# A sigmoid moved from VectorE's reciprocal to two ScalarE passes, and a new order of the first loads

## The edit

The sigmoid 1/(1+exp(-v)) is computed as exp(-ln(1+exp(-v))): ScalarE follows its exponentials with a Ln pass with a bias of 1 and an Exp pass with a scale of -1, over all blocks of a group at once, and VectorE's add and reciprocal are gone. VectorE's stage 5 now waits for the sigmoid itself. All four loads of x are issued back to back on SyncE's queue, and the three loads of weights are issued by ScalarE, ahead of its table load.

```diff
--- before.py
+++ after.py
@@ -64,10 +64,10 @@
 
 V = {n: i + 1 for i, n in enumerate(
     ["rden0", "rden1", "em0", "y0", "em1", "y1", "q1", "lift", "one_q", "re", "quot", "root", "u", "m", "w",
-     "ryn", "f", "one_x", "sig", "ssq", "ns", "re2", "quot2", "root2", "rn", "ren", "hsum", "diff", "F", "col0",
+     "ryn", "f", "ssq", "ns", "re2", "quot2", "root2", "rn", "ren", "hsum", "diff", "F", "col0",
      "o0", "o1"])}
 A = {n: i + 1 for i, n in enumerate(
-    ["acc0", "acc1", "e0", "e1", "q0", "ln1", "exp1", "ln_w", "ex", "ssq0", "ln2", "exp2", "exp_n"])}
+    ["acc0", "acc1", "e0", "e1", "q0", "ln1", "exp1", "ln_w", "ex", "ln_x", "sig", "ssq0", "ln2", "exp2", "exp_n"])}
 NV, NA = len(V), len(A)
 STAGES = range(10)
 PHASES = range(9)
@@ -268,12 +268,7 @@
                 G = slice(g * GB, (g + 1) * GB)
                 eng.dma_start(xs[:, G, :], x_blocks[:, G, :]).then_inc(x_in[g], 16)
 
-            load_x(0)
-            eng.dma_start(wa[:, :], w_att).then_inc(att_in, 16)
-            eng.dma_start(a2s[:, :], a2).then_inc(att_in, 16)
-            eng.wait_ge(zero_done, 1)
-            eng.dma_start(wg[1:P, 1:P], w_gcn).then_inc(gcn_in, 16)
-            for g in range(1, XG):
+            for g in range(XG):
                 load_x(g)
 
 
@@ -421,11 +416,7 @@
                                               in1=s["ryn"], op0=ALU.mult, op1=ALU.mult))
             if 5 in stages:
 
-                eng.wait_ge(ta, ab + A["ex"])
-                step(eng.tensor_scalar(out=yo, in0=yo, scalar1=1.0, scalar2=None, op0=ALU.add))
-                own("one_x")
-                step(eng.reciprocal(sigo, yo))
-                own("sig")
+                eng.wait_ge(ta, ab + A["sig"])
                 square_sums(sigo, "ssq", halves_of[1] if lean else range(n))
             if 6 in stages:
                 eng.wait_ge(ta, ab + A["ssq0"])
@@ -507,9 +498,13 @@
                 eng.wait_ge(td, vb + V["f"])
                 for b in range(n):
                     ins = eng.activation(yo[:, b, :], yo[:, b, :], ACT.Exp, scale=s["f"][:, b:b + 1])
-                step(ins, 1 if lean else 2)
+                step(ins)
+                eng.wait_ge(ta, ab + A["ex"])
+                step(eng.activation(yo, yo, ACT.Ln, bias=1.0))
+                eng.wait_ge(ta, ab + A["ln_x"])
+                step(eng.activation(sigo, yo, ACT.Exp, scale=-1.0), 1 if lean else 2)
             if 6 in phases and lean:
-                eng.wait_ge(td, vb + V["sig"])
+                eng.wait_ge(ta, ab + A["sig"])
                 step(square_sums(sigo, "ssq", halves_of[0]))
             if 7 in phases:
                 eng.wait_ge(td, vb + V["ns"])
@@ -840,6 +835,10 @@
                 ins.then_inc(sqH_done, 1)
 
             U = QN
+            eng.dma_start(wa[:, :], w_att).then_inc(att_in, 16)
+            eng.dma_start(a2s[:, :], a2).then_inc(att_in, 16)
+            eng.wait_ge(zero_done, 1)
+            eng.dma_start(wg[1:P, 1:P], w_gcn).then_inc(gcn_in, 16)
             eng.preload_act_table_set("natural_log_exp_and_others")
             def copy_zT(u):
                 B = slice(u * QB, (u + 1) * QB)
```

## What the kernel has to compute

```python
h = jnp.maximum(_layernorm(x, axis=-1), 0.0)
...                                         # log map, product with W_gcn, exp map
h = h_in @ W_att
e = h @ a_att[:F_] + (h @ a_att[F_:]).T
att = jnp.where(adj > 0, e, MASK_FILL)
att = jax.nn.softmax(att, axis=1)
h_prime = att @ h
emb = jax.nn.elu(h_prime)
emb = proj(emb, c)
out = expmap0(jax.nn.sigmoid(logmap0(emb, c)), c)
...
x = x + out
```

## The kernel as it stood

| | before |
|---|---|
| time, median of 3 runs (lowest to highest) | 220.85 us (220.82 to 222.0) |
| the profiled execution: its time, its span | 219.2 us, 217.4 us |
| VectorE busy, share of the span | 173.3 us, 80% |
| TensorE matmuls busy, share of the span | 153.0 us, 70% |
| ScalarE busy, share of the span | 75.2 us, 35% |
| VectorE reciprocal of the sigmoid (L427), six times | 26.5 us |
| adjacency transfers, share of the 16 DMA engines' span | 33.56 MB, 77.1% |

### Its profile

One profiled execution on the slowest core, in us unless ns is written; L12 is line 12 of the kernel. 1 busy time (PEld: TensorE's weight loads), 2 busy tenths in 40 slices (PEclk: granted clock), 3 DMA queues, 4 the chain that ended last, 5 costly groups with the idle time before them and its releaser, 6 DMA issues.

```text
span 217.4 us, 2828 instructions
## 1 busy us (share of the span) xinstructions
PE 153.0 (70%) x799; PEld 89.2 (41%) x810; DVE 173.3 (80%) x674; ACT 75.2 (35%) x302; POOL 47.8 (22%) x75
## 2 busy tenths in 40 slices
PE   0688500289999999999999999898608665846200
PEld 0477500145655656444464444453204443634100
DVE  0889998699984315989999899988994999895563
ACT  2336861196000026442128503265223333211320
POOL 2990000068861200330376500000000000000000
PEclk9999965559999999999999999999967859695555
DMA  4999999999999999999999999999999000004400
GB/s 118 301 216 214 213 216 213 213 214 214 211 214 215 213 211 216 214 212 213 215 216 210 215 216 210 214 216 212 213 215 200 11 3 0 0 0 188 176 0 27
DMA packets 11089, 38.07 MB, mean 175 GB/s; under 512 B 1472, under 2 KB 1856, under 8 KB 11072
## 3 DMA queue, kind: packets, MB, share of 16 engines
q0 software_dynamic: 9216, 33.56, 77.1%
q1 hardware_dynamic: 1856, 4.33, 5.7%
HBM read 69.34 MB, written 2.10 MB: 329 GB/s over the span
## 4 chain that ended last, share of the span: by engine, by line
DVE 44%; PE 37%; ACT 6%; DMA 5%; issue 4%; SPq 2%; DVEq 0%
PE acc L989 31%; DVE masks L748 9%; DVE y L427 9%; DMA xs<-in_x_dram 5%; DVE masks L614 3%; PE Z L530 3%; DVE y L387 3%; PE spare L976 3%; ACT y L509 3%; DVE xs L369 2%; DVE z L647 2%; SPq L269 1%; DVE E L359 1%; DVE E L383 1%; DVE masks L582 1%
## 5 line engine op out<-in xcount | busy, mean ns | idle before, releaser
L989 PE MATMUL acc<-masks,split 128*128 128x512 bf16 (+1 forms) x565 | 124.5, 377 | 23.3 <-DVE masks L748 22.8
L989 PEld LDWEIGHTS acc<-masks,split 128*128 128x128 f16 x576 | 59.0, 106 | 80.2 <-DVE masks L748 27.0
L748 DVE TENSOR_SCALAR masks<-raw,w_bf 128x1024 bf16<-128x1024 bf16 (+2 forms) x192 | 63.1, 389 | 7.2 <-PE acc L989 7.1
L544 POOL DMA_DIRECT2D raw<-in_adj_t_dram x64 | 46.6, 751 | 75.8 <-DVE masks L748 68.6
L427 DVE RECIPROCAL y<-y 128x1024 f32<-128x1024 f32 (+2 forms) x6 | 26.5, 4420 | 0.2
L476 ACT ACTIVATE E<-y 128x127 f32<-128x127 f32 x46 | 13.6, 297 | 32.0 <-DVE y L427 27.4
L589 DVE BATCH_NORM_STATS2 masks<-xs 128x6 f32<-128x128 f32 x32 | 6.6, 278 | 6.3 <-DMA xs<-in_x_dram 6.3
L488 ACT ACTIVATE E<-Z,s_rden 128x128 f32<-128x128 f32 x32 | 8.9, 379 | 7.0 <-DVE s_rden L377 7.0
L976 PEld LDWEIGHTS spare<-c_gr,H 128*128 128x128 f32 x64 | 10.2, 200 | 2.5 <-issue 0.3
L483 ACT ACTIVATE accS<-acc,hmean 128x512 f32<-128x512 f32 (+2 forms) x12 | 5.9, 542 | 15.0 <-PE acc L989 14.9
L509 ACT ACTIVATE y<-y,s_f 128x128 f32<-128x128 f32 x32 | 10.0, 389 | 2.4 <-DVE s_f L420 2.4
(11 more groups left out here) (129 smaller groups left out, 131.2 us busy)
## 6 DMA issues: line engine op xcount, KB each, us to landing
raw<-in_adj_t_dram POOLq DMA_DIRECT2D x64, 512.0 KB, 33.4
xs<-in_x_dram SPq DMA_DIRECT2D x4, 512.0 KB, 7.2
out_dram<-xs SPq DMA_DIRECT2D x3, 512.0 KB, 3.6
out_dram<-xs SPq DMA_DIRECT2D x1, 256.0 KB, 4.2
out_dram<-xs SPq DMA_DIRECT2D x2, 128.0 KB, 1.8
wa<-in_w_att_dram SPq DMA_DIRECT2D x1, 64.0 KB, 3.2
masks<-in_w_gcn_dram SPq DMA_DIRECT2D x1, 63.0 KB
masks<-in_a_dram SPq DMA_DIRECT2D x1, 0.5 KB, 3.5
```

What stands on the lines that cost most here:

```text
L544: eng.dma_start(raw[:, tile % SLOTS, :], adj_t[tile]).then_inc(raw_in[tile % SLOTS], 16)
L748: ins = eng.tensor_scalar(out=by_block(masks, tile % MASKS, c_i)[:, j, :], in0=by_block(raw, tile % SLOTS, c_i)[:, j, :], scalar1=0.0, sca ...
L989: ins = nc.tensor.matmul(sums[c_i][:, I], part[:, b, :], m[:, I], start=(part is hi and b == 0), stop=(part is lo and b == NB - 1))
```

## A guess before measuring

TensorE was taken to set the early pace, VectorE's chain to bound the kernel from about 140 us. Savings of 11.3, 1 (earlier groups) and 1 us (x) made 13.3 us, less a little: 208.5 us, 8 in 10 between 204.5 and 213.

## On the chip

The edit cost 5.9% of the run time.

The changed kernel takes 234.01 us (median of 4 runs, 232.8 to 234.56), against 220.83 us before: 1.059 times as long, with a 95% interval of 1.052 to 1.066. Its profiled execution took 233.86 us, with a span of 232.0 us against 217.4 us.

A forecast was written before the change was run, and what follows sets the result against it.

The forecast's parts named there:

- late weights: Loads of weights at the start: their delay, with new waits, takes only a little off the 13.3 us saved.
- x ahead of the weights: At the start, where VectorE waited for pieces of x: loading x first saves an estimated 1 us.
- worst case: Weights behind 2 MB of x delay products and adjacency 5 us; only 1.2 us saved survive: about 224.5 us; slower 0.02.
- the tail of the third wide column group: From about 140 us on, the chain runs through VectorE; sigmoid savings from this group to the end sum to 11.3 us.
- the earlier groups: First column groups, at TensorE's pace: VectorE's saving turns into waits for matmuls; 1 us counted.
- the sum of 11.3 us: Sigmoid savings: third wide group 5.2 us, four-block group 2.8 us, two-block groups 2.1 us and 1.2 us.
- forecast 5.2: Third wide group: add of 0.70 us and reciprocal of 6.57 us removed, 2.1 us of ScalarE exposed; 5.2 us saved.
- forecast 6.1: Behind the third wide group: four-block group saves 2.8 us, two-block groups 2.1 us and, at the very end, 1.2 us.
- The estimated pass of 1.02 us on 128x1024: Each added ScalarE pass in a wide group, at about 0.83 ns per element; two with hand-overs 2.1 us.
- that of 0.6 us on 128x512: Each of two ScalarE passes replacing the four-block group's add and 3.35 us reciprocal, partly hidden behind a mask tile.
- further table load: ScalarE: Ln and Exp already alternate with one table load, so the change adds none.

## Afterwards

### Why the prediction was wrong

The prediction was 208.5 us, faster with a chance of 0.95; the kernel took 234.01 us.

**The step that failed is the price of "late weights".** The prediction took 1 us off for x ahead of the weights, allowed "a little" for late weights, and in its worst case let the weights queue behind 2 MB of x and hold things up by 5 us. The load of W_gcn in fact released TensorE at 41.02 us in place of 7.75 us. It was not held for the length of x: x had landed by 10 us, and 33 of the rows of W_gcn had moved by 12 us. What held it was the adjacency stream, with which it shared its DMA engine. The load has 127 rows of 508 bytes. In the changed kernel 93 of them moved between 12 and 40 us, one per 0.30 us, which is the rate at which one of 16 engines moved large adjacency packets (90.5 in the same stretch). Before, this load stood on SyncE's queue ahead of the last three pieces of x, and had landed by 7.75 us, before the first packet of the adjacency moved; from 5.5 to 7.5 us 86 small packets moved there, one per 0.023 us.

**The main cause of the slower kernel is therefore this one load, in one piece of 127 rows, still moving when the adjacency stream starts.** Two runs show it. With the load cut into 112 and 15 rows, on the same queue and at the same place, W_gcn released TensorE at 9.28 us and the kernel took 205.48 us, 28.5 us less than with one piece. With the load in one piece on SyncE's queue behind x, the kernel took 239.41 us (one run) and the rows moved at nearly the same pace (97 in 30 us, one per 0.31 us), so that ScalarE's queue is not the cause. The packet records do not name the engine; that all rows stood on one engine follows from the rate, from the cure, and from the packets beyond the rows: 16 for each load of x with its 128 rows, 1 for W_gcn in one piece, 31 for its two pieces. The Trainium skill, page "DMA: Bandwidth & Descriptors", section "Why a DMA increments its semaphore by 16 and not by 1", says that a copy of 127 partitions from these queues is put on a single engine, since the number of engines has to divide the row count; the trace agrees, with rows that move at one engine's rate. The same page, section "Queues, rings and completion order", says that an engine serves its queues in turn, packet by packet, and that a packet is typically some 9 to 17 descriptors (single moves); the trace agrees on the turns, with 93 rows against 90.5 large packets for each engine, but not on their size, since here a turn was a single row.

**Why it went straight into the time.** The products with W_gcn and ScalarE's sums of their squares stand on the chain of waits, and the first masked product came at 72.14 us in place of 44.31 us. VectorE stood for 27.5 us, waiting for a ScalarE step of the normalisation that needs no product but stands behind them in ScalarE's program. Of the 33.3 us by which W_gcn was late, 5.4 us were absorbed, since VectorE had worked on x meanwhile: from the arrival of W_gcn to the first masked product it was busy for 13.6 of 31.1 us, against 31.5 of 36.6 us before. The new order of the loads by itself, with the reciprocal kept, took 247.21 us (one run) against 220.18 us: 27.0 us lost, none of it given back later.

**The sigmoid was forecast right.** The forecast was 11.3 us from the tail of the third wide column group on (the steps behind its sums, with the sigmoid) and 1 us in the earlier groups, where VectorE's saving was to turn into waits. The sigmoid alone took 208.88 us against 220.18 us, 11.3 us less, and that it equals the sum of 11.3 us is luck: the 1 us has to be added, and the main part began 1.6 us later in that run's trace. From the first masked product on its trace is 12.3 us shorter: 0.9 us before that tail, 5.1 us in it (forecast 5.2) and 6.2 us behind it (forecast 6.1). VectorE's waits for TensorE's products in the tails rose from 10.3 to 21.0 us. The estimated pass of 1.02 us on 128x1024 took 1.06 us, that of 0.6 us on 128x512 took 0.63 us, and in the third wide group 2.1 us of ScalarE took the place of 7.27 us of VectorE. ScalarE's passes brought no further table load.

**The gain from an early x was 1 us or more.** The term was 1 us. With W_gcn in two pieces the complete change took 205.48 us, 3.4 us less than the sigmoid alone with the old order of loads (208.88 us); the first masked product came at 42.68 us against 45.86 us. In the trace of the sigmoid alone VectorE waited 8.3 us for x, with the early x 5.3 us, all of that for the first piece. But in the trace of the kernel before, with the same old order, VectorE waited 6.3 us, only 1.0 us more than with the early x. So the old order varies, and no run here shows why; the gain lies between 1 and some 3 us.

The direction was wrong although both expected gains came, since a third effect, 27 us of late start, was taken for a remainder.

### What to carry to other kernels

Before a load is moved to another queue or behind another load, ask which transfers will be running while its packets move, and in how many lines its rows stand: the load whose rows stood in one line on one DMA engine, 127 rows here, landed within 5.6 us of its issue ahead of the stream, and took a turn with the stream's packets for each row once the stream was running (by estimate 127 turns of 0.30 us make 38 us). Two ways out were measured here: to cut such a load into pieces whose rows spread (112 and 15; 205.48 us), or to keep it ahead of the stream (208.88 us). The bytes of a transfer say little about when it lands: W_att, with 64 KB in 128 rows first on the same queue, landed 4.6 us after its issue, W_gcn, with 63 KB, after 39 us.

### What the runs showed of the hardware

A load of 63 KB in one piece took 39 us beside a stream of 214 GB/s, from ScalarE's queue as from SyncE's (43 us), and under 8 us in two pieces, which landed before the stream had its full rate. The stream lost nothing by it: with and without those rows the transfers ran at 213 to 214 GB/s. While the adjacency had all the engines' time, a row of 508 bytes and an adjacency packet of some 4.1 KB (5.93 MB over 1448 packets) were served one for one on the engine that they shared.
